# A two-layer transformer kernel: the mean context's weights load earlier, its products are spread over other waits and tiles, and the first feed-forward tile is computed in halves

### What is the reference?

```python
# third sublayer, on the layer norm of x (512 x 512)
wq_gu = ternary_quant(w_gate_up)
gate, up = jnp.split(jnp.einsum('bsd,hd->bsh', x, wq_gu), 2, axis=-1)   # 2048 each
h = _silu(gate) * up
hn = rms_norm(h)                                    # h / sqrt(mean(h*h) + eps), per token
out = jnp.einsum('bsh,dh->bsd', hn, ternary_quant(w_proj))

# fourth sublayer, with Z = layernorm(x): only the mean over time of the projected states is used
x = jnp.einsum('btd,ed->bte', kv, W_in) + b_in      # kv: the context, 8 x 2048 x 512 in this kernel's cutting
s = K * s + xt                                      # scan over time, K = sigmoid(decay)
proj = jnp.einsum('btd,ed->bte', states, W_out) + b_out
summary = jnp.mean(proj, axis=1, keepdims=True)     # one row for each of 8 batches
y = Z + summary                                     # then a layer norm with gamma and beta
```

### What was edited?

The loads of W_in, W_out and their biases are issued when the ternary weights are ready, not when the sublayer before is done; b_out is loaded as 8 rows and is added by VectorE, so its two products go. The state's pieces 0 and 1 follow the last product of the sublayer before, in the wait for the layer norm; pieces 2 and 3 go to tiles 1 and 2, and the summary's four products to tiles 4 to 7. They use banks 4 and 5 in place of 6 and 7. VectorE's steps on them move to tiles 3, 5, 9, 10 and 11. Tile 0's products are done for the first 256 tokens once two token blocks are split, and then for the others. ScalarE makes the first two `wp` tiles after round 0. The second half of the next sublayer's W_down is loaded once the summary is done. In the fifth sublayer ScalarE's first two casts of the last sublayer's weights (`ffn.high`) come directly after the first exponentials, in place of after the second and third.

```diff
     def sync(self, sp):
         d = self.c.dram
+        sp.dma_start(self.bias[0][:, :], d["L1_xattn_b_in"].unsqueeze(0)).then_inc(self.in_, 16)
+        sp.dma_start(self.bias[1][:, :], d["L1_xattn_b_out"].unsqueeze(0).broadcast_to([B, D])).then_inc(self.in_, 16)
         for n, name in enumerate(("in", "out")):
-            sp.dma_start(self.bias[n][:, :], d["L1_xattn_b_" + name].unsqueeze(0)).then_inc(self.in_, 16)
             sp.dma_start(self.wT[n][:, :, :], d["L1_xattn_W_" + name].rearrange("(c p) n -> p c n", p=P)).then_inc(self.in_, 16)
...
+    def tensor_state(self, pe, j):
+        c, nc, cs = self.c, self.c.nc, self.cs
+        if j == 0:
+            pe.wait_ge(cs.mean_ready, B)
+            pe.wait_ge(cs.geo_ok, 2)
+            pe.wait_ge(cs.memsets, 3)
+            pe.wait_ge(self.in_, 16 * 4)
+        cols, out = slice(j * P, (j + 1) * P), c.bank[:, 4, j * B:(j + 1) * B]
         for k in range(C):
+            nc.tensor.matmul(out, self.wT[0][:, k, cols], cs.uT[:, k, :], start=(k == 0), stop=False)
+        ins = nc.tensor.matmul(out, self.bias[0][:, cols], cs.tot[:, 1, :], start=False, stop=True)
+        if j == C - 1:
+            ins.then_inc(self.s_done, 1)
+    def tensor_summary(self, pe, k):
+        if k == 0:
+            pe.wait_ge(self.cs.s_out, 1)
+        ins = self.c.nc.tensor.matmul(self.c.bank[0:B, 5, :], self.stT[:, k, :], self.wT[1][:, k, :], start=(k == 0), stop=(k == C - 1))
+        if k == C - 1:
+            ins.then_inc(self.s_done, 1)
...
 # TernaryFFN.scalar
+        def projection(f):
+            nc.scalar.copy(self.wp[f % 2][:, :], self.w.pT[:, f, :]).then_inc(self.wp_ok, 1)
         round_(0, True)
+        projection(0)
+        projection(1)
...
             if f >= 2:
                 act.wait_ge(self.y_done, f - 1)
-            nc.scalar.copy(self.wp[f % 2][:, :], self.w.pT[:, f, :]).then_inc(self.wp_ok, 1)
+                projection(f)
...
 # TernaryFFN.tensor
-        round_(0, True)
-        with pe.Fori(1, FT // 2 - 1) as i:
-            round_(i, False)
-        round_(FT // 2 - 1, False, (self.cy.tensor_state, self.cy.tensor_summary))
+        def among(f):
+            if f in (1, 2):
+                self.cy.tensor_state(pe, f + 1)
+            if 4 <= f < 4 + C:
+                self.cy.tensor_summary(pe, f - 4)
+        early, late = slice(0, 2 * P), slice(2 * P, N)
+        pe.wait_ge(c.ln_lo, M * self.ln.t + 2)
+        for n in range(2):
+            product(0, n, early)
+        pe.wait_ge(c.ln_lo, M * self.ln.t + M)
+        for n, done in enumerate((self.g_done, self.u_done)):
+            product(0, n, late).then_inc(done, 1)
+        round_(0, True, among)
+        for i in range(1, 4):
+            round_(i, False, among)
+        with pe.Fori(4, FT // 2) as i:
+            round_(i, False)
...
 # Int8Attention.scalar
         exponentials(0)
+        for t in range(2):
+            self.ffn.high(act, t)
         turned(3)
         probabilities(0)
         exponentials(1)
-        self.ffn.high(act, 0)
         integers(0)
         probabilities(1)
         exponentials(2)
-        self.ffn.high(act, 1)
...
 # the order on the queue that issues the loads
+                sp.wait_ge(ternary.q_ok, ternary.STEPS)
+                ffn0.cy.sync(sp)
                 after_diff(sp)
                 turned = ffn0.down
-                ffn0.cy.sync(sp)
                 turned.load_first(sp)
+                sp.wait_ge(ffn0.cy.s_done, 2)
+                turned.load_second(sp)
                 sp.wait_ge(ffn0.u_done, FT)
                 weights1.sync(sp)
-                sp.wait_ge(sums.s_out, 2)
-                turned.load_second(sp)
...
 # TensorE, between the two sublayers
                 diff.tensor(pe)
+                pe.wait_ge(diff.y_add, 1)
+                for j in range(2):
+                    ffn0.cy.tensor_state(pe, j)
                 after_diff(pe)
                 ffn0.tensor(pe, summary)
```

More of the change, by code:

```diff
@@ L386, in __init__ @@
         self.wT = [sb(f"wT{n}", [P, C, D]) for n in range(2)]
-        self.bias = [sb(f"bias{n}", [1, D]) for n in range(2)]
+        self.bias = [sb("bias0", [1, D]), sb("bias1", [B, D])]
         self.onehot = sb("onehot", [B, N], F32R)
@@ L396, in sync @@
         d = self.c.dram
+        sp.dma_start(self.bias[0][:, :], d["L1_xattn_b_in"].unsqueeze(0)).then_inc(self.in_, 16)
+        sp.dma_start(self.bias[1][:, :], d["L1_xattn_b_out"].unsqueeze(0).broadcast_to([B, D])).then_inc(self.in_, 16)
         for n, name in enumerate(("in", "out")):
-            sp.dma_start(self.bias[n][:, :], d["L1_xattn_b_" + name].unsqueeze(0)).then_inc(self.in_, 16)
             sp.dma_start(self.wT[n][:, :, :], d["L1_xattn_W_" + name].rearrange("(c p) n -> p c n", p=P)).then_inc(self.in_, 16)
-    def tensor_state(self, pe):
+    def tensor_state(self, pe, j):
@@ L402, in tensor_state @@
         c, nc, cs = self.c, self.c.nc, self.cs
[L403 to L416, removed]
-        for k in range(C):
[L418 to L423, removed]
@@ L425, in vector_summary @@
-    def vector_summary(self, dve):
-        v, cs = self.c.nc.vector, self.cs
[L427 to L437, removed]
+        if j == 0:
[3 more added lines that the diff above has]
+            pe.wait_ge(self.in_, 16 * 4)
@@ new lines, in vector @@
+    def vector(self, dve, f):
+        v, cs = self.c.nc.vector, self.cs
+        if f == 3:
+            dve.wait_ge(self.s_done, 1)
+            v.tensor_copy(self.stT[:, :, :], self.c.bank[:, 4, 0:C * B].rearrange("p (c b) -> p c b", c=C)).then_inc(cs.s_out, 1)
+        if f == 5:
+            v.tensor_copy(self.onehot[:, :], self.c.onehot[:, :]).then_inc(cs.s_out, 1)
+        if f == 9:
+            dve.wait_ge(self.s_done, 2)
+            v.tensor_tensor(cs.summary[:, :], self.c.bank[0:B, 5, :], self.bias[1][:, :], ALU.add).then_inc(cs.s_out, 1)
+        if f == 10:
+            dve.wait_ge(cs.s_out, 3)
+            v.tensor_copy(self.halves[0][:, :], cs.summary[:, :]).then_inc(cs.s_out, 1)
+        if f == 11:
+            dve.wait_ge(cs.s_out, 4)
+            v.tensor_tensor(self.halves[1][:, :], cs.summary[:, :], self.halves[0][:, :].bitcast(F32), ALU.subtract).then_inc(cs.s_out, 1)
@@ L1873, in __init__ @@
         sem = lambda name: core.sem("dh_" + name)
-        self.w_in = sem("w_in")
+        self.w_in, self.first_in = sem("w_in"), core.raw_full[0]
+        self.first = 32 * core.fills[0] + 16 * 3
         self.done, self.evicted, self.stored = sem("done"), sem("evicted"), [sem(f"stored{n}") for n in range(2)]
     def load_first(self, sp):
-        sp.dma_start(self.matrix[:, :], self.c.dram["hadamard16"]).then_inc(self.summary.in_, 16)
+        sp.dma_start(self.matrix[:, :], self.c.dram["hadamard16"]).then_inc(self.first_in, 16)
         src = self.c.dram["L1_ffn_W_down"].rearrange("n p o -> p n o")
         for n in range(2):
-            sp.dma_start(self.groups[0][:, n * C:(n + 1) * C, :], src[:, n * C:(n + 1) * C, :]).then_inc(self.summary.in_, 16)
+            sp.dma_start(self.groups[0][:, n * C:(n + 1) * C, :], src[:, n * C:(n + 1) * C, :]).then_inc(self.first_in, 16)
     def load_second(self, sp):
@@ L1896, in tensor @@
     def tensor(self, pe, n):
+        if n == 0:
+            pe.wait_ge(self.first_in, self.first)
         if n == self.HALF:
@@ L1958, in gpsimd_squares @@
         pool.wait_ge(self.h_ok, FT)
-        pool.wait_ge(self.cy.in_, 16 * 7)
+        pool.wait_ge(self.cy.in_, 16 * 4)
+        pool.wait_ge(self.down.first_in, self.down.first)
     def scalar(self, act):
@@ L1997, in vector @@
             dve.wait_ge(self.e_ok, f + 1)
[L1998 to L2001, removed]
+            self.cy.vector(dve, f)
             dve.wait_ge(self.u_done, f + 1)
@@ L2006, in vector @@
         low(FT - 1)
-        self.cy.vector_halves(dve)
         dve.wait_ge(self.ss_done, 1)
@@ L2028, in tensor, with product, round_ @@
         self.ln.tensor(pe)
-        pe.wait_ge(c.ln_lo, M * self.ln.t + M)
         pe.wait_ge(w.q_ok, w.STEPS)
-        def round_(i, first, between=None):
+        def product(f, n, tokens):
+            for j in range(C):
+                for part in (self.to.xTh, self.to.xTl):
+                    ins = nc.tensor.matmul(c.bank[:, n, tokens], w.guT[:, j, f * P + n * F0:(f + 1) * P + n * F0], part[:, j, tokens],
+                                           start=(j == 0 and part is self.to.xTh), stop=(j == C - 1 and part is self.to.xTl))
+            return ins
+        def round_(i, first, among=None):
             for k in range(2):
                 for n, done in enumerate((self.g_done, self.u_done)):
-                    if n and between:
-                        between[k](pe)
+                    if n and among:
+                        among(2 * i + k)
+                    if first and k == 0:
+                        continue
                     if not first:
@@ L2051, in tensor @@
             if f == 0:
-                pe.wait_ge(self.cy.cs.s_out, 2)
```

(1 more changed line is left out.)

### What did one profiled run look like?

One profiled execution on the slowest core, in us unless ns is written; L12 is line 12 of the kernel. 1 busy time (PEld: TensorE's weight loads), 2 busy tenths in 40 slices (PEclk: granted clock), 3 DMA queues, 4 the chain that ended last, 5 costly groups with the idle time before them and its releaser, 6 DMA issues.

```text
span 957.0 us, 13986 instructions
## 1 busy us (share of the span) xinstructions
PE 843.7 (88%) x5323; PEld 634.6 (66%) x5323; DVE 615.8 (64%) x1052; ACT 479.5 (50%) x802; POOL 169.1 (18%) x169
## 2 busy tenths in 40 slices
PE   4887899899979878999999997998967666999997
PEld 4786555476868667888878884454743544888885
DVE  7544457466876559999999986432677878433333
ACT  2355467322365478778787743542334443434331
POOL 2042444000035410000000000331031012111112
PEclk9999899899989978999999999997988776999999
DMA  8830245576012355344533004003232610211201
GB/s 281 310 120 1 83 152 195 186 285 232 29 55 90 110 175 164 101 122 144 154 125 112 29 23 169 10 0 110 89 117 98 253 47 1 66 48 63 67 0 45
DMA packets 49628, 106.77 MB, mean 112 GB/s; under 512 B 6484, under 2 KB 25868, under 8 KB 45982
## 3 DMA queue, kind: packets, MB, share of 16 engines
q1 hardware_dynamic: 48670, 95.31, 30.2%
q0 software_dynamic: 896, 10.62, 2.9%
HBM read 100.67 MB, written 5.24 MB: 111 GB/s over the span
## 4 chain that ended last, share of the span: by engine, by line
PE 71%; DVE 14%; ACT 8%; issue 3%; DMA 2%; POOL 1%; SPq 1%; ACTq 0%; DVEq 0%
PE banks L41 15%; PE banks L43 14%; PE banks L42 14%; PE banks L2041 6%; PE banks L359 2%; PE banks L2055 2%; PE banks L2056 2%; PE banks L1664 2%; PE banks L1262 1%; ACT wa_cTh L838 1%; PE banks L1855 1%; PE banks L1293 1%; PE banks L1265 1%; ACT tw_wide L1822 1%; ACT wa_qr L857 1%
## 5 line engine op out<-in xcount | busy, mean ns | idle before, releaser
L157 POOL TENSOR_TENSOR w_low<-w_raw,w_high 128x256 fp32r<-128x256 f32 (+2 forms) x44 | 58.2, 1331 | 173.6 <-ACT w_high L153 173.5
L153 ACT CAST w_high<-w_raw 128x1024 fp32r<-128x1024 f32 (+2 forms) x74 | 56.9, 780 | 27.2 <-PE banks L43 21.4
L41 PE MATMUL banks<-da_xT_high,w_high 128*128 128x512 f32 x128 | 52.5, 410 | 1.4 <-DVE da_xT_low L208 1.4
L41 PE MATMUL banks<-hf_xhh,w_high 128*128 128x512 f32 (+1 forms) x136 | 51.7, 380 | 0.6 <-DVE hf_xhl L2708 0.6
L43 PE MATMUL banks<-hf_xhh,w_low 128*128 128x512 f32 (+1 forms) x136 | 51.9, 381 | 0.0
L42 PE MATMUL banks<-hf_xhl,w_high 128*128 128x512 f32 (+1 forms) x136 | 51.8, 381 | 0.0
L2041 PE MATMUL banks<-ff_xT_high,tw_guT 128*128 128x512 f16 x128 | 49.8, 389 | 1.4 <-DVE ff_xT_low L208 1.4
L43 PE MATMUL banks<-da_xT_high,w_low 128*128 128x512 f32 x128 | 51.0, 398 | 0.0
L42 PE MATMUL banks<-da_xT_low,w_high 128*128 128x512 f32 x128 | 50.7, 396 | 0.0
L2041 PE MATMUL banks<-ff_xT_low,tw_guT 128*128 128x512 f16 x128 | 49.7, 388 | 0.0
L2624 POOL TENSOR_TENSOR hf_hl<-hf_h,hf_hh 128x512 fp32r<-128x512 f32 x16 | 24.3, 1520 | 124.6 <-ACT hf_hh L2680 124.6
(11 more groups left out here) (421 smaller groups left out, 2506.8 us busy)
## 6 DMA issues: line engine op xcount, KB each, us to landing
cs_rows<-in_ctx SPq DMA_DIRECT2D x24, 1024.0 KB, 5.2
tw_raw<-in_L_ffn_w_gate_up SPq DMA_DIRECT2D x16, 512.0 KB, 4.3
hf_raw<-in_L_ffn_W_up SPq DMA_DIRECT2D x16, 512.0 KB, 3.6
w_raw<-in_L_xattn_W_o SPq DMA_DIRECT2D x8, 512.0 KB
w_raw<-in_L_attn_Wq SPq DMA_DIRECT2D x8, 512.0 KB
w_raw<-in_L_attn_Wk SPq DMA_DIRECT2D x8, 512.0 KB
w_raw<-in_L_attn_Wv SPq DMA_DIRECT2D x8, 512.0 KB
w_raw<-in_L_attn_Wo SPq DMA_DIRECT2D x8, 512.0 KB
```

Of the source, the lines that this page charges most:

```text
L41: nc.tensor.matmul(out, a[0], b[0], start=start, stop=False)
L153: self.nc.scalar.copy(self.wh[k][:, 0:cols], self.raw[k][:, 0:cols]).then_inc(self.split_hi[k], 1)
L157: self.nc.gpsimd.tensor_tensor(self.wl[k][:, 0:cols], self.raw[k][:, 0:cols], self.wh[k][:, 0:cols].bitcast(F32), ALU.subtract).then_inc(s ...
```

### How fast was the old version?

| what | value |
|---|---|
| time, median of 3 runs | 960.53 us (958.29 to 966.46) |
| the profiled execution's own time / its span | 959.07 us / 957.0 us |
| TensorE matmul busy | 843.7 us (88%) |
| VectorE, ScalarE, GpSimd busy | 615.8, 479.5, 169.1 us |
| TensorE's share of the chain that ended last | 71% |
| of it line 2041, the feed-forward's gate and up products | 6% |
| VectorE's and ScalarE's share of that chain | 14%, 8% |

### What happened to the run time?

Change in run time: -1.3%.

| | before | after |
|---|---|---|
| time, median | 959.48 us (958.29 to 966.46, 4 runs) | 948.04 us (947.15 to 949.52, 4 runs) |
| ratio, with its 95% interval | | 0.9873 [0.9828, 0.9919] |
| span of the profiled execution | 957.0 us | 945.2 us |
| TensorE matmul busy | 843.7 us | 840.4 us |
| start of the transposes to the first addition to x behind the projection | 587.79 to 699.30, 111.51 us | 587.09 to 686.97, 99.88 us |

The kernel became 1.3% faster. Of the 11.8 us between the two spans, 11.63 lie in the feed-forward stage; 0.7 were there before it began, in stages where the change only moves loads and fills a wait. Behind it 0.5 us were lost, where a gain of 2.3 us had been forecast.

A forecast was written before the change was run, and what follows sets the result against it. The prediction took TensorE to bound the feed-forward stage and summed 6.7 + 2.5 + 1.5 + 1.2 + 2.3 = 14.2 us, from 960.5 to 946.3 us, range 941.5 to 952.

The forecast's parts named there:

- State and summary off the path: Feed-forward stage: state's block, slow products behind and summary cost 12.8 us; two pieces and the summary without bias remain; saves 6.7 us.
- The pause ahead of the projection and its half clock: Feed-forward stage's end: TensorE's wait for the weight tile goes, 2.5 us, and the half clock behind it, worth 1.5 us.
- The first tile in halves: Feed-forward stage's start: the first tile starts as soon as the transposes end, some 1.2 us earlier.
- What the prediction feared: Strongest way to the other side: 8-column products ahead of the transposes carry a fallen clock into the first tiles, 4 us.
- The casts: Fifth sublayer: earlier casts move GpSimd's subtraction off VectorE's scalings, both on the chain; 2.8 us, of which 2.3 counted.
- the fifth sublayer's term: The 2.3 us gain counted for GpSimd's subtraction no longer lying over VectorE's scalings in the fifth sublayer.
- The likeliest case: Whole kernel: all terms together save 14.2 us, from 960.5 to 946.3 us.

### Why the prediction came out as it did

The main cause of the measured outcome is TensorE's own path in the feed-forward stage, which fell from 111.5 to 99.9 us; the fifth sublayer, counted as a gain of 2.3 us, gave 0.1 us back, since TensorE stood still for 3.4 us there, most likely for its own code. Forecast were 14.2 us less, to 946.3; measured were 11.4 us between the medians, to 948.0, and 11.8 between the profiled spans.

**State and summary off the path: right.** The prediction took the state's block, the slow products behind it and the summary as 12.8 us, and what would be left on the path as 6.1, a gain of 6.7. Left were two pieces of 1.10 us and four summary products of 0.95, 6.0 us: a gain of 6.75. (A piece was forecast at 1.3 us and the summary at 3.5, and they took 1.1 and 3.8; the two misses cancel, which is luck.) What the prediction left out is that the wide products behind each piece slow down, 3.56 us for 16 in place of 3.46; that takes back some 0.35 us, so 6.4 came. With the blocks put back in their old places alone, the stage grew by 3.5 us only: there the state's block took 5.01 us, since the clock fell as it ended, against 6.19 us in the kernel before, where it fell inside; the slow products behind cost 0.35 us less, and the summary's bias products (0.95 us) stayed out. So 3.5 us are shown by undoing, and the rest is read from the rows of the kernel before.

The granted clock shows it: the state's 40 products of 8 columns, 5 to 6 us in a row, were followed or already met by 0.50 (half of 2.4 GHz); two pieces of ten and the four summary products, each between products of 512 columns, ran at 1.00 throughout 594.2 to 652.3 us. The other two pieces lay in the norm's wait, and the transposes behind them ran at 0.56, as in the kernel before, which had nothing there.

**The pause ahead of the projection and its half clock: right.** 2.5 and 1.5 us were forecast. TensorE's pause is gone, and the projection up to the first addition to x fell from 35.89 to 34.32 us. With the weight tiles made late again and nothing else changed, the pause was 2.62 us, the clock behind it 0.50, and the stage 4.1 us longer.

**The first tile in halves: right.** Forecast 1.2 us; the start of the transposes to the end of tile 0 fell from 8.20 to 7.09 us, and with the tile whole again the stage was 1.56 us longer. What the prediction feared, that 8-column products ahead of the transposes carry a low clock into the first tiles, did not happen: the clock fell during the transposes as before (a mean of 0.56 over 3.1 us in both kernels) and was 1.00 from 594 on.

**The casts: the step that failed.** The prediction took two VectorE scalings of 1.82 and 2.02 us in place of 0.49, called both on the chain, and took 2.3 us for them. The mechanism was right: with the casts earlier the scalings take 0.48 and 0.49 us. The Trainium skill, in "SBUF — State Buffer", "Terms", says of the port pair that VectorE and GpSimd share that it is locked for a whole instruction and that the loser blocks; the traces agree, as a scaling that lay over GpSimd's subtraction took 1.35 to 2.02 us, in two kernels, and each ended 0.3 us after the subtraction. What failed is the silent assumption that nothing else would come to stand on the chain: VectorE's next step reads TensorE's score products, and TensorE stopped for 3.36 us among them, on the chain, and ran at half clock for 10.2 us behind that. With the casts put back alone the sublayer took 53.87 us against 53.95, so their move was worth nothing here.

**The stop: a block of TensorE's code that came late.** Two things were shown. It is a place in the code: it lies behind the same 47th of 64 products in every kernel of this code length, 16 products later in the one with 16 products fewer ahead, and it is gone with two loop passes written out, some 130 more instructions ahead. And it goes with one 16 kB packet of the instruction queue: TensorE goes on 2.3 to 2.5 us after that packet's start in all six traces that have the stop. Which engine's code a packet holds the trace doesn't say; that it is TensorE's is taken from this regularity. The change moved the code itself, by writing out more rounds and halving a tile; the kernel before shows no stop in this sublayer, with the DMA engines as full.

That the packet was late because the DMA engines were full is likely, not shown. With the 4 MB load of W_down and the loads behind it held back, the DMA engines were idle, the packet came 2.5 to 2.7 us earlier than in two kernels of the same pace, and the stop was 0.39 us. But that is one execution, and in the kernel with the state's and the summary's blocks back, of the same code length, the packet came as early under a load of some 400 GB/s and the stop was 1.15 us.

What the stop cost is known better: the sublayer took 52.0 us with a stop of 0.39 us and 52.1 with none, in place of 53.9. In the four kernels with a stop of 3.0 us or more TensorE then ran at half clock for 6.8 to 10.2 us behind it, where the stop was short or missing the clock stood at 1.00 directly behind this place. The kernel before, with the casts late and no stop, also took 53.9 us, so the 1.8 us may be what the casts are worth; the clock differed there too, and no run separates the two.

The Trainium skill, in "Runtime: NRT & Kernel Launch", "Instruction fetch mechanics", says that an engine's code is refilled in 16 KiB blocks of 256 instructions over a DMA queue of its own, and that crossing into a new block is mostly hidden. The block's size agrees with the packets here (16 kB); "mostly hidden" did not hold in this burst of 64 short products, where TensorE stopped for 3.4 us.

What stays open: when a block is asked for and what decides how long it takes; under load the packet started 5.0 to 7.8 us behind the same point of the code. The kernel with the shifted code also ran at half clock through the stretch ahead, which gives the code more time; that its stop is gone for the place alone is not shown. The remaining 0.4 us that the stretch between the two stages grew, 54.7 to 55.1 us, was not tried either.

**The size of it all.** The likeliest case was 14.2 us and 11.4 came, within the range: 11.9 us were forecast for the feed-forward stage and 11.6 measured there, so most of the miss is the fifth sublayer's term, 2.3 us forecast and 0.1 lost. The stop could not be read from the kernel before, which has none.

### What carries over to other kernels?

Small products cost TensorE least in short pieces between wide ones or in a wait it has anyway; gathered in a block of 5 us they were also followed by a halved clock here. Look in every wait for a buffer that could be filled early by an engine with time to spare: two copies of weight tiles queued behind the last tile's steps cost 4 us, the clock behind the pause included. And whoever unrolls or splits anything moves all the code behind it: where TensorE runs through many short instructions, look at the trace for idle time put down to "issue", and shift the code or the load before judging what the edit was worth.

### What did the runs show of the hardware?

TensorE stopped in the middle of like products until 2.3 to 2.5 us after the start of a single 16 kB instruction packet: for 3.0 to 3.4 us in four kernels beside some 400 GB/s of loads, 1.15 us in a fifth, and 0.39 us with the DMA engines idle. Behind the four long stops it ran at half clock for 6.8 to 10.2 us. Whole kernels' times don't show this, a stretch of the trace does. The same 40 small products took 5.01 us in one execution and 6.19 us in another, by where in them the clock fell.
